# A six-layer decoder on one core: two queues for the first loads, maxima copied once and added by short matmuls, another order of steps

## What was changed

The maxima are copied once into a tile of 128 columns, without the scaling that put each row into its own place, and added by sixteen matmuls of 128 columns in place of four of 512; `pick` has a 0/1 block for each of 8 rows. VectorE no longer adds the norms' epsilon; GpSimd does. The first loads are issued by two engines, small arrays are merged, and each group of later weights waits for the group two before it. All five orders of steps are new. In TensorE's order the fillers fall from 140 to 117, `bias` stands behind the first `l0_S` steps, and `m_b` and `m_o` of batches 12 and 13 stand later.

```diff
 def max_rows(w, stage):
     slot = wait_full(act, w, stage)
-    for i in range(4):
-        ins = nc.scalar.activation(mx[w.u][:, i, :], at_bank(slot)[:, 0:128], ACT.Copy, scale=row4[:, i:i + 1])
-    ins.then_inc(bank_free[slot], 1)
+    nc.scalar.activation(mx[w.u][:, :], at_bank(slot)[:, 0:128], ACT.Copy).then_inc(bank_free[slot], 1)
...
 def keys0(w, stage):
...
-    for g in range(4):
-        nc.tensor.matmul(bank(slots, g), group(pick, g)[:, k, :], flat(mx[u], g, 0, 4), start=False, stop=False, skip_group_check=True)
+    for i in range(4):
+        for g in range(4):
+            nc.tensor.matmul(bank(slots, g)[:, 128 * i:128 * i + 128], group(pick, g)[:, 4 * k + i, :], group(mx[u], g)[:, :],
+                             start=False, stop=False, skip_group_check=True)
     add_mask(slots, causal_kq)
-
-def add_maxima(slots, u):
-    for g in range(4):
-        ins = nc.tensor.matmul(bank(slots, g), group(pick, g)[:, 0, :], flat(mx[u], g, 0, 4), start=False, stop=True, skip_group_check=True)
...
 def keys_x(w, stage):
...
-    add_maxima(slots, u)
+    for r in range(4):
+        for g in range(4):
+            ins = nc.tensor.matmul(bank(slots, g)[:, 128 * r:128 * r + 128], group(pick, g)[:, r, :], group(mx[u], g)[:, :],
+                                   start=False, stop=(r == 3), skip_group_check=True)
...
 def keys16(w, stage, keys, row_max):
...
-        add_maxima(slots, u)
+        for j in range(4):
+            for g in range(4):
+                ins = nc.tensor.matmul(bank(slots, g)[:, 128 * j:128 * j + 128], group(pick, g)[:, j, :], group(mx[u], g)[:, :],
+                                       start=False, stop=True, skip_group_check=True)
...
 def rstd(w, layer):
     wait_use(pool, w, var_ready, NORM_USE[layer], 7)
-    if layer == "c_rms":
-        nc.gpsimd.tensor_scalar(st[w.u][:, 10:11], st[w.u][:, 12:13], RMS_EPS, None, ALU.add).then_inc(eps_added[w.u], 1)
-        wait_use(pool, w, eps_added, 1, 1)
+    of, eps = (12, RMS_EPS) if layer == "c_rms" else (9, LN_EPS)
+    nc.gpsimd.tensor_scalar(st[w.u][:, 10:11], st[w.u][:, of:of + 1], eps, None, ALU.add).then_inc(eps_added[w.u], 1)
+    wait_use(pool, w, eps_added, NORM_USE[layer], 7)
...
 def statistics(u):
     link(nc.vector.bn_stats(st[u][:, 0:6], yb[u][:, :]))
-    link(nc.vector.bn_aggr(st[u][:, 8:10], st[u][:, 0:6]))
-    nc.vector.tensor_scalar(st[u][:, 10:11], st[u][:, 9:10], LN_EPS, None, ALU.add).then_inc(var_ready[u], 1)
+    nc.vector.bn_aggr(st[u][:, 8:10], st[u][:, 0:6]).then_inc(var_ready[u], 1)
...
 # first loads, the second queue
+    nc.scalar.dma_start(w_qk0[:, :, D:2 * D], cols[:, :, D:2 * D]).then_inc(keys_loaded, 16)
+    nc.scalar.dma_start(w_qk0[:, :, 0:D], cols[:, :, 0:D]).then_inc(first_loaded, 16)
+    nc.scalar.dma_start(tables[:, 0:640], t["tables"][:, 0:640]).then_inc(masks_loaded, 16)
+    nc.scalar.dma_start(tables[:, 640:2176], t["tables"][:, 640:2176]).then_inc(early_loaded, 16)
+    nc.scalar.dma_start(w_p0[:, :, :], t["w_p0"].rearrange("(k p) n -> p k n", p=128)).then_inc(early_loaded, 16)
+    nc.scalar.dma_start(ident_p0[:, :], t["ident_p0"]).then_inc(early_loaded, 16)
...
 # first loads, the first queue
+    sp.dma_start(xa[u][:, 0:D], t["xa"][w.batch][:, 0:D]).then_inc(keys_loaded, 16)
+    sp.dma_start(small[:, :], t["small"]).then_inc(first_loaded, 16)
+    sp.dma_start(w_v0[:, :, :], by_rows("w_v0")).then_inc(first_loaded, 16)
+    sp.dma_start(xa[u][:, D:3 * D], t["xa"][w.batch][:, D:3 * D]).then_inc(in_loaded[u], 16)
...
 # weights of later layers
+    before = list(LATER)[:list(LATER).index(stage)][-2:]
+    if len(before) == 2:
+        wait_landed(sp, before[0])
+    for to, source in later(stage):
+        sp.dma_start(to, source).then_inc(landed[stage], 16)
```

More of the change, by code:

```diff
@@ L25 @@
 PE_ORDER = """
[L26 to L29, removed]
@@ L66 @@
[L66 to L69, removed]
+l0_qkv.0:0*9 l0_qkv.1:2 l0_S0.0:46 l0_S1.0:02*2 bias.0:2 l0_mx.0:4*10 l0_P0.0:60*2 l0_P1.0:24 l0_S0.1:60 l0_V0a.0:2 l0_V0b.0 l0_V1a.0 l0_V1b.0 l0_qkv.2:4
@@ new lines @@
+l0_S1.11:04 l0_o.10:2 c_mx.8:3 f_o.9:6 c_P0.8:02 x0_S0.10:46 l1_xT.9:0 c_V0a.8:1 c_V0b.8 x0_S1.10:24 m_b.7:0 l1_qkv.9:6 c_kv.10:1 m_o.7:0 l0_mx.11:2
+x0_mx.10:3 l1_P0.9:46 x0_P0.10:20 c_o.8:4 l1_V0a.9:5 l1_V0b.9 x0_P1.10:62 l1_o.9:0 x0_V0.10:1 l0_P0.11:46 x0_V1.10 l0_qkv.12:2 m_xT.8:0 l0_P1.11:46 c_xT.9:1
+l0_V0a.11:0 l0_V0b.11 l0_S0.12:24 m_a.8:1 c_qg.9:6 l0_V1a.11 l0_V1b.11 f_xT.10:7 c_S0.9:24 f_gu0.10:6 f_gu1.10:1 l0_S1.12:24 c_mx.9:0 l0_o.11:6 f_o.10:7
+m_b.8:6 c_P0.9:02 x0_S0.11:46 l1_xT.10:0 c_V0a.9:1 c_V0b.9 x0_S1.11:24 l1_qkv.10:6 c_kv.11:0 m_o.8:1 l0_mx.12:2 x0_mx.11:3 l1_P0.10:46 x0_P0.11:20 c_o.9:4
@@ new lines @@
+l1_V0a.10:5 l1_V0b.10 x0_P1.11:62 l0_P0.12:04 l1_o.10:6 m_xT.9:7 x0_V0.11:2 x0_V1.11 l0_qkv.13:6 l0_P1.12:02 l0_V0a.12:4 l0_V0b.12 c_xT.10:5 l0_S0.13:60
+m_a.9:5 c_qg.10:2 f_xT.11:3 l0_V1a.12 l0_V1b.12 c_S0.10:60 f_gu0.11:2 f_gu1.11:5 l0_S1.13:60 l0_o.12:4 c_mx.10:5 f_o.11:2 c_P0.10:64 x0_S0.12:02 m_b.9:6
+c_V0a.10:7 c_V0b.10 l1_xT.11:6 x0_S1.12:40 l1_qkv.11:2 c_kv.12:6 m_o.9:7 x0_mx.12:4 l1_P0.11:02 x0_P0.12:46 c_o.10:0 l1_V0a.11:1 l1_V0b.11 x0_P1.12:24
+l1_o.11:6 l0_mx.13:7 m_xT.10:1 x0_V0.12:0 x0_V1.12 l0_P0.13:24 l0_qkv.14:6 m_a.10:1 c_xT.11:0 l0_P1.13:24 c_qg.11:0 l0_S0.14:62 f_xT.12:1 l0_V0a.13:0
@@ new lines @@
+x0_P0a.2 x0_P0b.2 l1_n.1 x0_P1a.2 x0_P1b.2 m_xT.0 l0_P0a.3 l0_P0b.3 c_rms.1 m_a.0 l0_P1a.3 c_xn.1 l0_P1b.3 l0_qv.4 c_xT.1 x0_ln.2 c_qg.1 f_xT.2 f_gu0.2
+f_gu1.2 c_mx.1 l0_ln.3 c_P0a.1 c_P0b.1 l1_xT.2 l1_q.2 m_b.0 c_kv.3 x0_mx.3 x0_P0a.3 x0_P0b.3 l1_n.2 x0_P1a.3 x0_P1b.3 l0_mx.4 m_xT.1 c_rms.2 l0_P0a.4 c_xn.2
+l0_P0b.4 l0_qv.5 c_xT.2 m_a.1 x0_ln.3 l0_P1a.4 l0_P1b.4 f_xT.3 c_qg.2 f_gu0.3 f_gu1.3 m_b.1 c_mx.2 l0_ln.4 c_P0a.2 c_P0b.2 l1_xT.3 l0_mx.5 l1_q.3 c_kv.4
+x0_mx.4 x0_P0a.4 x0_P0b.4 l1_n.3 x0_P1a.4 x0_P1b.4 l0_P0a.5 l0_P0b.5 c_rms.3 l0_qv.6 m_xT.2 c_xn.3 l0_P1a.5 c_xT.3 l0_P1b.5 m_a.2 c_qg.3 x0_ln.4 f_xT.4
@@ L98 @@
+c_P0a.13 c_P0b.13 l0_ln.15 l1_xT.14 l1_q.14 x0_mx.15 x0_P0a.15 x0_P0b.15 x0_P1a.15 x0_P1b.15 c_kv.15 l1_n.14 m_a.12 x0_ln.15 f_xT.15 c_rms.14 c_xn.14 f_gu0.15
+c_xT.14 f_gu1.15 c_qg.14 m_xT.13 m_a.13 l1_xT.15 l1_q.15 c_mx.14 c_P0a.14 c_P0b.14 l1_n.15 m_b.12 m_b.13 c_rms.15 c_xn.15 c_xT.15 c_qg.15 m_xT.14 c_mx.15
+m_a.14 c_P0a.15 c_P0b.15 m_b.14 m_xT.15 m_a.15 m_b.15
 """
 DVE_ORDER = """
-l0_k.0 bias.0 l0_k.1 l0_S0a.0 l0_S0b.0 l0_S1a.0 l0_S1b.0 l0_S0a.1 l0_mx.0 l0_S0b.1 l0_S1a.1 l0_S1b.1 l0_mx.1 w_f.0 l0_t.0 l0_n.0 l0_o.0 x0_S0a.0 x0_S0b.0
@@ L101 @@
-x0_S1a.0 x0_S1b.0 x0_mx.0 l0_k.2 w_c.0 x0_t.0 x0_n.0 x0_r.0 mask.2 l0_S0a.2 l0_S0b.2 l0_t.1 mask.1 mask.3 mask.0 l0_n.1 f_gu0.0 f_gu1.0 l0_o.1 l0_S1a.2
-l0_S1b.2 f_o.0 x0_S0a.1 f_ln.0 l0_mx.2 x0_S0b.1 x0_S1a.1 x0_S1b.1 x0_mx.1 l1_kv.0 l1_P0a.0 l1_P0b.0 l1_o.0 l1_ln.0 x0_t.1 x0_n.1 x0_r.1 l0_k.3 l0_S0a.3
-l0_S0b.3 l0_t.2 c_S0a.0 c_S0b.0 l0_n.2 c_mx.0 f_gu0.1 f_gu1.1 l0_o.2 l0_S1a.3 l0_S1b.3 f_o.1 l0_mx.3 f_ln.1 x0_S0a.2 x0_S0b.2 c_t.0 x0_S1a.2 c_n.0 x0_S1b.2
-l1_kv.1 x0_mx.2 mask.4 c_o.0 l1_P0a.1 l1_P0b.1 c_ln.0 l0_k.4 l1_o.1 m_a.0 l1_ln.1 m_b.0 x0_t.2 x0_n.2 x0_r.2 l0_S0a.4 l0_S0b.4 l0_t.3 l0_n.3 c_S0a.1 c_S0b.1
@@ L117 @@
-m_ln.6 l1_P0b.8 c_o.7 c_ln.7 l1_o.8 l1_ln.8 l0_k.11 x0_t.9 x0_n.9 x0_r.9 l0_S0a.11 m_a.7 l0_S0b.11 m_b.7 l0_t.10 c_S0a.8 c_S0b.8 l0_n.10 c_mx.8 f_gu0.9
-f_gu1.9 l0_S1a.11 l0_o.10 l0_S1b.11 f_o.9 l0_mx.11 f_ln.9 x0_S0a.10 x0_S0b.10 c_t.8 x0_S1a.10 c_n.8 x0_S1b.10 l1_kv.9 x0_mx.10 mask.12 m_o.7 l1_P0a.9 m_ln.7
-l1_P0b.9 c_o.8 c_ln.8 l1_o.9 l1_ln.9 x0_t.10 x0_n.10 x0_r.10 m_a.8 l0_k.12 m_b.8 l0_S0a.12 l0_S0b.12 l0_t.11 l0_n.11 c_S0a.9 c_S0b.9 c_mx.9 f_gu0.10 f_gu1.10
-l0_S1a.12 l0_o.11 l0_S1b.12 f_o.10 l0_mx.12 f_ln.10 x0_S0a.11 x0_S0b.11 c_t.9 x0_S1a.11 c_n.9 x0_S1b.11 l1_kv.10 x0_mx.11 mask.13 m_o.8 l1_P0a.10 m_ln.8
@@ L129 @@
-m_o.12 x0_r.15 m_ln.12 c_o.13 c_S0a.14 c_S0b.14 c_ln.13 c_mx.14 f_gu0.15 f_gu1.15 f_o.15 f_ln.15 m_a.13 m_b.13 l1_kv.15 l1_P0a.15 l1_P0b.15 c_t.14 c_n.14
-l1_o.15 l1_ln.15 c_o.14 c_ln.14 c_S0a.15 c_S0b.15 c_mx.15 m_a.14 m_b.14 c_t.15 c_n.15 m_o.13 c_o.15 m_ln.13 c_ln.15 m_a.15 m_b.15 m_o.14 m_ln.14 m_o.15
-m_ln.15
+l0_k.0 l0_k.1 l0_S0a.0 l0_S0b.0 l0_S1a.0 l0_S1b.0 l0_mx.0 bias.0 w_f.0 l0_S0a.1 l0_S0b.1 l0_t.0 l0_n.0 l0_o.0 l0_k.2 l0_S1a.1 l0_S1b.1 x0_S0a.0 x0_S0b.0
+x0_S1a.0 x0_S1b.0 l0_mx.1 x0_mx.0 l0_S0a.2 w_c.0 l0_S0b.2 x0_t.0 x0_n.0 x0_r.0 mask.2 mask.1 l0_t.1 mask.0 l0_n.1 mask.3 f_gu0.0 f_gu1.0 l0_o.1 l0_S1a.2
@@ new lines @@
+l0_S1b.2 f_o.0 x0_S0a.1 f_ln.0 x0_S0b.1 l0_mx.2 x0_S1a.1 x0_S1b.1 x0_mx.1 l1_kv.0 l1_P0a.0 l1_P0b.0 l1_o.0 l1_ln.0 x0_t.1 x0_n.1 x0_r.1 l0_k.3 l0_S0a.3
+l0_S0b.3 l0_t.2 l0_n.2 c_S0a.0 c_S0b.0 c_mx.0 f_gu0.1 f_gu1.1 l0_o.2 l0_S1a.3 l0_S1b.3 f_o.1 x0_S0a.2 f_ln.1 x0_S0b.2 l0_mx.3 x0_S1a.2 x0_S1b.2 x0_mx.2
+l1_kv.1 c_t.0 c_n.0 l1_P0a.1 l1_P0b.1 mask.4 c_o.0 c_ln.0 l1_o.1 x0_t.2 l1_ln.1 m_a.0 x0_n.2 m_b.0 x0_r.2 l0_k.4 l0_t.3 l0_n.3 l0_S0a.4 l0_S0b.4 c_S0a.1
```

(165 more changed lines are left out.)

200 lines of the change are left out of this document (81 added, 119 removed).

## The computation

```python
x = ln(x + alibi_attention(x))          # l0: 32 heads of 8, causal, qkv and projection with bias
x = ln(x + attention(x, ctx, ctx))      # x0: channels of x as queries, 8 groups of 16
x = ln(x + swiglu(x))                   # f:  gate/up 256 -> 704, down 704 -> 256, with scales
x = ln(x + decayed_attention(x))        # l1: 16 heads of 16, decay in place of a softmax
x = ln(x + gated_cross(rms(x), ctx))    # c:  16 heads, masked memory, tanh gate, RMS norm first
x = ln(x + mixture(x))                  # m:  dense 256x256 plus top-2 of 8 rank-16 experts
```

## Where the time went without the edit

| what | value |
|---|---|
| median of 3 runs | 790.73 us (790.52 to 792.68) |
| profiled execution, its own time | 790.76 us |
| its span in the profile | 789.0 us |
| TensorE busy (PE) | 746.4 us, 95% of the span |
| weight loads (PEld, beside PE) | 566.1 us, 72% |
| VectorE busy (DVE) | 594.2 us, 75% |
| ScalarE busy (ACT) | 350.3 us, 44% |
| GpSimd busy (POOL) | 104.1 us, 13% |
| chain that ended last: PE, ACT, DVE | 83%, 6%, 5% |

### Profiler output for the unedited kernel

One profiled execution on the slowest core, in us unless ns is written; L12 is line 12 of the kernel. 1 busy time (PEld: TensorE's weight loads), 2 busy tenths in 40 slices (PEclk: granted clock), 3 DMA queues, 4 the chain that ended last, 5 costly groups with the idle time before them and its releaser, 6 DMA issues.

```text
span 789.0 us, 24308 instructions
## 1 busy us (share of the span) xinstructions
PE 746.4 (95%) x10399; PEld 566.1 (72%) x10416; DVE 594.2 (75%) x1375; ACT 350.3 (44%) x737; POOL 104.1 (13%) x220
## 2 busy tenths in 40 slices
...
DMA packets 19994, 27.55 MB, mean 35 GB/s; under 512 B 6320, under 2 KB 14384, under 8 KB 19760
## 3 DMA queue, kind: packets, MB, share of 16 engines
q1 hardware_dynamic: 19888, 25.99, 10.2%
...
## 4 chain that ended last, share of the span: by engine, by line
PE 83%; ACT 6%; DVE 5%; issue 3%; SPq 1%; DMA 1%; POOL 1%; POOLq 0%; ACTq 0%; DVEq 0%
PE psum L842 18%; PE psum L835 11%; PE psum L1074 10%; PE psum L954 8%; PE psum L877 5%; PE psum L902 4%; PE psum L869 4%; PE psum L969 3%; ACT pb L531 3%; PE psum L856 3%; PE psum L828 3%; PE psum L910 2%; PE psum L893 2%; PE psum L921 2%; ACT mx L524 2%
## 5 line engine op out<-in xcount | busy, mean ns | idle before, releaser
L640 DVE TENSOR_REDUCE nm<-psum 128x8 f32<-128x1024 f32 (+1 forms) x160 | 189.3, 1213 | 24.8 <-PE psum L856 18.9
L476 POOL TENSOR_TENSOR st<-st,small 128x1 f32<-128x1 f32 x112 | 62.7, 560 | 621.9 <-DVE st L650 620.6
L1074 PEld LDWEIGHTS psum<-xt,w_gu 128*128 128x128 f32 x704 | 79.8, 192 | 7.0 <-issue 6.1
L1074 PE MATMUL psum<-xt,w_gu 128*128 128x128 f32 x704 | 82.8, 277 | 0.4 <-DVE nm L640 0.3
L531 ACT ACTIVATE pb<-psum,small 128x1024 f32<-128x1024 f32 x64 | 69.1, 1111 | 29.7 <-PE psum L856 26.9
L531 ACT ACTIVATE pb<-psum 128x1024 f32<-128x1024 f32 x64 | 62.4, 1022 | 36.0 <-PE psum L885 36.0
L524 ACT ACTIVATE mx<-psum,small 128x128 bf16<-128x128 f32 x192 | 54.7, 370 | 49.5 <-PE psum L1044 49.2
L681 DVE STREAM_TRANSPOSE kz<-psum 128x512 f32<-128x512 f32 x48 | 34.1, 711 | 30.3 <-PE psum L969 23.8
L580 ACT ACTIVATE kz<-psum 128x512 f32<-128x512 f32 (+1 forms) x32 | 15.7, 490 | 90.4 <-PE psum L1074 90.4
L954 PE MATMUL psum<-pb,v 128*32 128x128 f32 x1536 | 51.7, 276 | 3.4 <-ACT pb L531 2.3
L954 PEld LDWEIGHTS psum<-pb,v 128*32 128x32 f32 x1536 | 39.1, 109 | 15.4 <-issue 10.8
...
## 6 DMA issues: line engine op xcount, KB each, us to landing
...
```

Source lines behind the costliest of these rows:

```text
L476: by_root = nc.gpsimd.tensor_tensor(st[w.u][:, 11:12], st[w.u][:, 10:11], minus_half, ALU.pow)
L640: nc.vector.tensor_reduce(dst, at_bank(s).rearrange(dims, **kw), AX.X, ALU.max, negate=True).then_inc(bank_free[s], 1)
L1074: ins = nc.tensor.matmul(at_bank(s)[:, 128 * a:128 * a + 128], w_gu[:, k, first + 128 * a:first + 128 * a + 128], xt[u][:, k, :], start=(k ...
```

## A guess before measuring

The prediction took TensorE to set the pace in the overlapped batches. From 790.7 us it added 6 for the matmuls and took off 6 at the start, 3 at the end and 1 between: about 787 us, range 776 to 800.

## Timing with the edit

New time over old: 0.9852, so faster.

The changed kernel takes 779.37 us (median of 4 runs, 779.06 to 779.79) against 790.67 us: ratio 0.9852, 95% interval 0.9835 to 0.9869, 11.3 us faster.

The account below looks back on a forecast made before the run.

Parts of the forecast that it names:

- the short matmuls: Maxima addition on TensorE, 80 stages: sixteen 128-column matmuls replace four of 512, twelve more weight loads each; 6 us more.
- the head: Kernel start: two load queues give back some 4 us; later bias sum and shorter maxima copies help; together about 6 us.
- the tail: Kernel end: four maxima copies become one, VectorE gives up an addition, later mixture steps replace fillers; 3 us less.
- the steady part: Overlapped batches: the new order can win at most 3.77 us of idle per 200 us; 1 us less taken.
- the wait of 5.97 us on the chain: Kernel start: TensorE said to wait for the first loads behind one queue's issues; two queues give back some 4 us.
- relief for ScalarE counts little in the overlapped batches: Sixteen overlapped batches: TensorE, busy 196.23 of 200 us, sets the pace, so ScalarE and VectorE relief counts little.
- The strongest way to the other side: Short matmuls bound by weight loads take 0.45 us, not 0.30; 80 stages add 18 us, 799 us; slower overall: chance 0.36.

## Looking back

### Why the prediction was right in direction and too small

Forecast was 787 us, a gain of 3.7 us; measured were 779.4 us, a gain of 11.3 us. The main cause of the outcome: the new order of steps, which only the short copy of the maxima makes usable, and the new first loads (two queues, fewer and merged arrays) together took time without real work, in which TensorE is idle or multiplies zeros, from its two ends. Such time fell from 27.5 to 21.3 us in the first 60 us and from 33.9 to 28.2 us after 700 us; between 100 and 700 us it did not fall (12.3 to 14.0 us). The prediction's sum was 6 us more for the short matmuls, 6 less at the head, 3 less at the tail and 1 less in the steady part; the profiles have 1.9 less for all real matmuls, 5.0 less up to 100 us, 5.7 less after 700 us and 1.7 more between.

- **The step that failed: the cost of the short matmuls.** The prediction charged 6 us, 0.08 us for each of 80 stages (five in each of sixteen batches), because sixteen matmuls need twelve more weight loads than four. It took that from the causal mask, sixteen bf16 matmuls in 0.36 us, but those stream 512 columns each. Sixteen of 128 columns, four at a time on four row groups, took 0.22 us in the changed kernel, as long as four of 512 before. With the short matmuls and the single copy alone the kernel took 793.1 us beside 791.7 us, at most 2.5 us more by the interval, net of what the shorter copy gives back. Without this charge the prediction's own sum is 781 us. The Trainium skill, page "TensorE: Matmul & The Clock Gate", section "Back-to-back issue gap", gives about 81 ns per matmul for sustained pairs of a weight load and a matmul of 128 columns; the trace does not agree for this shape, since each row group did four in 0.22 us, 55 ns apiece.
- **The head: about right in size, with one wait misread.** The prediction expected some 6 us from the earlier loads, from the bias sum moved behind the first scores and from shorter copies. Up to 100 us the time without real work fell by 5.0 us (6.2 won up to 60 us, 1.2 lost after it). The first scores began at 13.94 us in place of 19.01 us. The prediction took the wait of 5.97 us on the chain for that for the first loads; it was that for the second batch's `x`, which stood behind all first loads in the one queue, and the first batch's matmuls had begun at 4.99 us. With all loads put back as before, the kernel took 785.9 us. There the second batch's sixteen matmuls took 3.78 us, at a granted clock of 0.50, where they take 1.95 us now (3.39 us in the kernel before), which is part of the gain too. The first matmul of the feed-forward layer began at 66.4 us before and at 61.8 us now, but at 63.5 us with only the orders put back and at 68.0 us with only the loads put back.
- **The tail: right in kind, about half the size.** Forecast 3 us, measured 5.7 us. With four scaled copies and wide matmuls put back, TensorE was without real work for 32.1 us after 700 us in place of 28.2 us, so 3.9 us of it need the shorter copies. They need the order as well: with all but the orders changed it was 33.2 us, against 33.9 us before.
- **The steady part: wrong in sign.** Forecast a win of 1 us, measured a loss of 1.7 us. Where the loss comes from stays open. The prediction charged nothing there for the epsilon on GpSimd, yet TensorE now waits 3.7 us for `xs`, the output of a norm, between 100 and 700 us. Such a wait, of 2.9 to 3.7 us, is in all five kernels with the epsilon on GpSimd, with either set of orders and either set of loads, and in none of the three with it on VectorE. Its net cost is small, as other waits fall: the middle has 13.6 us without real work in the kernel before with the new maxima alone, and 14.0 us with the new loads and epsilon added.
- **Adding the parts one by one was wrong as a method, though the runs had to show it.** The prediction held that relief for ScalarE counts little in the overlapped batches. In the old order that is so: with the single copy and the short matmuls alone the kernel gained nothing (ratio 1.0015). In the new order it is false. That order puts the maxima's transposes of two layers next to each other, with about 1 us of matmuls until the first result is needed. The new order alone made the kernel before slower by 1.7%. Three extra plain copies per maxima step, with all else as changed, cost 7 to 8 us, and four scaled copies with the wide matmuls 18 to 20 us; at one such place in the middle TensorE waited 0.55 and 1.26 us for them. How much of the 18 to 20 us is the copies' time, and whether the wide matmuls have a part in it, stays open. Order, short copy and GpSimd's epsilon together, with the old loads, gave a ratio of 0.9917 (5 to 6.5 us); the new loads gave the rest, as much again. With the old orders and all else changed, 787.2 us remained: TensorE was without real work for 25.5 us in the first 60 us and for 33.2 us after 700 us, nearly as before. The bias sum's wait for its loads, 0.90 us ahead of the first scores there, is not the reason; what the order wins in the head lies from 30 to 60 us (11.8 us without real work there, 5.9 us in the changed kernel).

The strongest way to the other side, 799 us by matmuls bound by their weight loads, did not come about: the 0.22 us rules it out. Not tried by themselves: the second queue without the other changes to the loads, the scaled copies with the short matmuls, and the epsilon on GpSimd. Its addition took 0.30 us in one norm at the end of the chain, and VectorE gave up an instruction of 0.16 us there.
